# Graph attention on one core: loads in turns, a third buffer of turned x, and a new order of work in the first batch

### What does this kernel compute?

```python
Wh = jnp.einsum('bnd,od->bno', h, W)
a1, a2 = (a[:D, 0], a[D:, 0])
s1 = Wh @ a1
s2 = Wh @ a2
e = jax.nn.leaky_relu(s1[:, :, None] + s2[:, None, :], negative_slope=0.2)
e = jnp.where(adj > 0, e, NEG_INF)
attention = jax.nn.softmax(e, axis=-1)
h_prime = jnp.einsum('bij,bjd->bid', attention, Wh)
...
x = _layernorm(x + h_prime, axis=-1)
```

### What does the change do?

Six things change. The first loads are asked for as x, adjacency, x, adjacency instead of four of x and then four of adjacency. Turned x has three buffers instead of two. In the first batch TensorE turns the first code pair after tile 4 (before: after 5) and the second after tile 11 (before: after 10). VectorE makes its two masks ahead of tile 0 and after tile 1 (before: after 2 and 4), and the fold and pack of the third pair come behind the last weight quad instead of ahead of it. ScalarE makes the masks of quads 5 and 6 behind tile 15 (before: after 14 and 15). In all groups the weights take their per-neighbour factor from the words themselves, and its copy to cq by VectorE goes.

```diff
--- before.py
+++ after.py
@@ -80,6 +80,7 @@
     STEPS = B * NT
     GROUPS = B * GN
     XS = 3
+    XT = 3
     assert GN == 4 and NT == 4 * TQ and GR == 512
 
     xf = x.rearrange("b n d -> (b n) d")
@@ -109,13 +110,12 @@
         xg = sb("xg", [P, XS, R, D])
         xr = sb("xr", [P, 2, R, D])
         wt_hl = sb("wt_hl", [P, 2, KB, NM], F16)
-        xT = sb("xT", [P, 2, 2, KB, P], F16)
+        xT = sb("xT", [P, XT, 2, KB, P], F16)
         yb = sb("yb", [P, 2, R, D])
         dj = sb("dj", [P, 2])
         qc = sb("qc", [P, STEPS, 2])
         words = sb("words", [P, STEPS, 2])
         down = sb("down", [P, 4, 2])
-        cq = sb("cq", [P, 2, TQ])
         rd = sb("rd", [P, 2])
         st = sb("st", [P, 2, 6])
         mv = sb("mv", [P, 2, R, 2])
@@ -301,8 +301,7 @@
 
             for X in range(4):
                 load_x(X)
-            for c in range(4):
-                load_quad(0, c, 0)
+                load_quad(0, X, 0)
             load_x(4)
             for c in range(3):
                 load_quad(1, c, c + 1)
@@ -435,11 +434,12 @@
                     mm = pe.transpose(ps_x[n % 2][:, kb * P:(kb + 1) * P], home[:, n % R, kb * P:(kb + 1) * P], ident[:])
                 mm.then_inc(xT_ps, 1)
 
-            def project(i):
-
+            def project(n):
+
+                i = n % 2
                 for kb in range(KB):
                     for xp, wp in PARTS:
-                        mm = pe.matmul(ps_w[i][:, 0:NM], xT[:, i, xp, kb, :], wt_hl[:, wp, kb, :],
+                        mm = pe.matmul(ps_w[i][:, 0:NM], xT[:, n % XT, xp, kb, :], wt_hl[:, wp, kb, :],
                                        start=(kb == 0 and xp + wp == 0), stop=(kb == KB - 1 and wp == 1))
                 mm.then_inc(wh_ps, 1)
 
@@ -471,15 +471,16 @@
                     if n + 2 <= NT:
                         x_tile(n + 2)
                     wait(pe, lo_ok, n - 1)
-                    project(n % 2)
+                    project(n)
+                    if n == 4:
+                        code_pair(0, 0, 0)
                     if n == 5:
 
                         pe.wait_ge(words_ok, 1)
                         for i in range(TQ):
                             mm = pe.transpose(acc[0][:, i * P:(i + 1) * P], words[:, i, 0:1].broadcast_to([P, P]), ident[:])
                         mm.then_inc(row_ps, 1)
-                        code_pair(0, 0, 0)
-                    if n == 10:
+                    if n == 11:
                         code_pair(1, 1, 2)
 
             first_batch()
@@ -498,7 +499,7 @@
                     if at.proj:
 
                         pe.wait_ge(lo_ok, n - 1)
-                        project(c % 2)
+                        project(n)
                     wait(pe, y_ok, s - 1 + U0)
                     for q in range(4):
                         if s == 0 and q == 3:
@@ -561,8 +562,8 @@
             def x_high(n):
 
                 act.wait_ge(xT_ps, n + 1)
-                wait(act, wh_ps, n - 1)
-                nc.scalar.activation(xT[:, n % 2, 0], ps_x[n % 2][:, 0:KB * P].rearrange("p (k o) -> p k o", k=KB),
+                wait(act, wh_ps, n - XT + 1)
+                nc.scalar.activation(xT[:, n % XT, 0], ps_x[n % 2][:, 0:KB * P].rearrange("p (k o) -> p k o", k=KB),
                                      ACT.Copy, scale=XW_SCALE).then_inc(xT_hi_ok, 1)
 
             def values(n):
@@ -627,8 +628,10 @@
                         nc.scalar.activation(s1r[:, 0], acc[0][:], ACT.Copy).then_inc(s1_in[0], 16)
                     if n in (8, 12):
                         store_row(n // 4 - 1)
-                    if n in (5, 8, 12, 14, 15):
-                        mask_quad((5, 8, 12, 14, 15).index(n) + 2)
+                    if n in (5, 8, 12):
+                        mask_quad((5, 8, 12).index(n) + 2)
+                mask_quad(5)
+                mask_quad(6)
 
             first_batch()
 
@@ -696,9 +699,9 @@
             def x_low(n):
 
                 dve.wait_ge(xT_hi_ok, n + 1)
-                nc.vector.scalar_tensor_tensor(out=xT[:, n % 2, 1],
+                nc.vector.scalar_tensor_tensor(out=xT[:, n % XT, 1],
                                                in0=ps_x[n % 2][:, 0:KB * P].rearrange("p (k o) -> p k o", k=KB),
-                                               scalar=XW_SCALE, in1=xT[:, n % 2, 0],
+                                               scalar=XW_SCALE, in1=xT[:, n % XT, 0],
                                                op0=ALU.mult, op1=ALU.subtract).then_inc(xT_ok, 1)
 
             def value_low(n):
@@ -797,50 +800,42 @@
                                                        ALU.logical_shift_right, ALU.bitwise_and)
                 last.then_inc(edges_ok, 1)
 
-            def neighbours(c, first):
-
+            def weights(c, m, slot, first):
+
+                wait(dve, edges_ok, m + 1)
                 wait(dve, words_ok, first + c + 1)
-                return link(nc.vector.tensor_scalar(cq[:, c % 2], words[:, bass.ds((first + c) * TQ, TQ), 1],
-                                                    1.0, None, ALU.mult))
-
-            def weights(c, m, slot, quad):
-
-                wait(dve, edges_ok, m + 1)
-                wait(dve, dve_chain, quad)
                 for j in range(TQ):
                     last = nc.vector.scalar_tensor_tensor(out=w[:, slot, c * TQ + j], in0=s1r[:, slot],
-                                                          scalar=cq[:, c % 2, j:j + 1],
+                                                          scalar=words[:, (first + c) * TQ + j, 1:2],
                                                           in1=edge_bytes[:, j * GR:(j + 1) * GR],
                                                           op0=ALU.max, op1=ALU.mult)
                 last.then_inc(w_ok, 1)
 
             def first_quad(q):
 
-                quad = neighbours(q, 0)
                 unpack(q, q // 2, q)
                 dve.wait_ge(s1_in[0], 16)
-                weights(q, q, 0, quad)
+                weights(q, q, 0, 0)
 
             def first_batch():
 
+                first_mask(0)
                 for n in range(NT):
                     if n + 2 <= NT:
                         x_low(n + 2)
                     value_low(n)
+                    if n == 1:
+                        first_mask(1)
                     if n == 2:
-                        first_mask(0)
-                    if n == 4:
-                        first_mask(1)
                         fold(0, 0)
                         pack(0, 0)
                     if n == 9:
                         fold(1, 1)
                         pack(1, 1)
-                    if n == 15:
-                        fold(2, 0)
-                        pack(2, 0)
                     if n in (5, 8, 12, 15):
                         first_quad((5, 8, 12, 15).index(n))
+                fold(2, 0)
+                pack(2, 0)
 
             first_batch()
 
@@ -861,7 +856,6 @@
                     if rows.on:
                         rows.residual()
                     if at.split:
-                        quad = neighbours(c, (at.G + 1) // GN * GN)
                         unpack(c, at.G * 2 + 2 + c // 2, m)
                     if rows.on:
                         rows.moments()
@@ -871,7 +865,7 @@
                         if c == 0:
 
                             wait(dve, s1_in[1 - gpar], 32 * b + 16 * gp + 16 * ((gpar + 1) // 2) + 16)
-                        weights(c, m, 1 - gpar, quad)
+                        weights(c, m, 1 - gpar, (at.G + 1) // GN * GN)
                     if at.proj:
                         value_low(n)
```

### Where does the old version spend its time?

How to read it: one execution, slowest core, us unless ns; L and a number is a source line. 1 busy time by engine, 2 the same in 40 slices (tenths; PEclk the granted TensorE clock), 3 DMA queues, 4 the chain that set the end, 5 groups by cost and what they waited for, 6 DMA issues and landing times.

```text
span 849.8 us, 19474 instructions
## 1 busy us (share of the span) xinstructions
PE 822.0 (97%) x7314; PEld 722.2 (85%) x7314; DVE 769.8 (91%) x2012; ACT 538.6 (63%) x776; POOL 161.1 (19%) x582
## 2 busy tenths in 40 slices
PE   6589999999999999999999999999999999999996
PEld 4478888888888888888888888888888888888885
DVE  4889999999999999989999999999999999999972
ACT  5677666676676666666766766666667667665411
POOL 0001212112121121121121121211211211112221
PEclk9899999999999999999999999999999999999999
DMA  9699999999899999999999899999999999899300
GB/s 313 204 214 319 274 226 207 251 275 260 206 231 232 240 262 263 228 204 238 240 269 258 247 233 214 226 247 274 258 220 232 211 247 238 242 239 233 120 26 26
DMA packets 139999, 194.28 MB, mean 229 GB/s; under 512 B 20992, under 2 KB 70400, under 8 KB 139904
## 3 DMA queue, kind: packets, MB, share of 16 engines
q1 hardware_dynamic: 106640, 176.18, 81.7%
q10 hardware_dynamic: 33264, 16.84, 7.2%
HBM read 176.16 MB, written 16.84 MB: 227 GB/s over the span
## 4 chain that ended last, share of the span: by engine, by line
PE 92%; DMA 2%; DVE 1%; ACT 0%; issue 0%; SPq 0%; ACTq 0%
PE acc L451 27%; PE acc L452 26%; PE acc L450 26%; PE ps_w L442 9%; PE ps_x L435 3%; DMA xr<-in_x 2%; PE ps_c L460 2%; DVE w L811 0%; ACT mask L594 0%; DVE ps_e L796 0%; DVE mask L774 0%; SPq L293 0%; DVE yb L739 0%; DVE code L782 0%; DVE in_range L890 0%
## 5 line engine op out<-in xcount | busy, mean ns | idle before, releaser
L451 PE MATMUL acc<-v,w 128*128 128x257 f16 x2048 | 562.6, 275 | 0.0
L450 PE MATMUL acc<-v,w 128*128 128x257 f16 x2048 | 558.2, 273 | 0.4 <-DVE w L811 0.4
L452 PE MATMUL acc<-v,w 128*128 128x257 f16 x2048 | 556.1, 272 | 0.0
L811 DVE SCALAR_TENSOR_TENSOR w<-s1r,cq,ps_e 128x512 f32<-128x512 f32 x512 | 346.3, 737 | 0.7 <-issue 0.2
L594 ACT ACTIVATE mask<-adj_q,consts 128x2048 uint8<-128x2048 int32 x126 | 327.1, 2596 | 6.7 <-DMA adj_q<-in_adj 4.1
L450 PEld LDWEIGHTS acc<-v,w 128*128 128x128 f16 x2048 | 198.3, 97 | 30.9 <-DVE w L811 0.7
L452 PEld LDWEIGHTS acc<-v,w 128*128 128x128 f16 x2048 | 201.9, 99 | 26.3
L451 PEld LDWEIGHTS acc<-v,w 128*128 128x128 f16 x2048 | 199.0, 97 | 25.7
L611 ACT ACTIVATE yb<-yb,nb,rs 128x256 f32<-128x256 f32 x128 | 76.9, 601 | 131.2 <-POOL nb L405 131.2
L565 ACT ACTIVATE xT<-ps_x 128x256 f16<-128x256 f32 x128 | 49.1, 384 | 132.8 <-PE ps_x L435 121.3
L398 POOL TENSOR_TENSOR ve<-mv,consts 128x1 f32<-128x1 f32 x128 | 24.6, 192 | 510.8 <-DVE mv L751 510.8
(11 more groups left out here) (63 smaller groups left out, 382.6 us busy)
## 6 DMA issues: line engine op xcount, KB each, us to landing
adj_q<-in_adj SPq DMA_DIRECT2D x128, 1024.0 KB, 11.8
xr<-in_x SPq DMA_DIRECT2D x33, 512.0 KB, 15.4
out_y<-yb ACTq DMA_DIRECT2D x32, 512.0 KB
xg<-in_x SPq DMA_DIRECT2D x31, 512.0 KB, 10.2
s1r<-s_rows SPq DMA_DIRECT2D x31, 256.0 KB, 9.4
s_rows<-words ACTq DMA_DIRECT2D x31, 2.0 KB
w_sb<-in_L_gnn_W SPq DMA_DIRECT2D x1, 256.0 KB, 2.9
a_sb<-in_L_gnn_a SPq DMA_DIRECT2D x1, 2.0 KB, 2.6
```

The source lines that it names most:

```text
L450: pe.matmul(out, w_half[:, gpar, t, HIGH, rows], v[:, par, t, HI, 0:DV], start=(t == 0), stop=False)
L451: pe.matmul(out, w_half[:, gpar, t, HIGH, rows], v[:, par, t, LO, 0:DV], start=False, stop=False)
L452: mm = pe.matmul(out, w_half[:, gpar, t, LOW, rows], v[:, par, t, HI, 0:DV], start=False, stop=(t == NT - 1))
L811: last = nc.vector.scalar_tensor_tensor(out=w[:, slot, c * TQ + j], in0=s1r[:, slot], scalar=cq[:, c % 2, j:j + 1], in1=edge_bytes[:, j * ...
```

### How fast was the old version?

| | before |
|---|---|
| median of 3 runs | 852.57 us (850.53 to 855.06) |
| profiled execution, time / span | 851.57 us / 849.8 us |
| TensorE busy | 822.0 us (97%) |
| VectorE busy | 769.8 us (91%) |
| ScalarE busy | 538.6 us (63%) |
| share of TensorE in the chain that ended last | 92% |
| aggregation, three lines of 2048 matmuls each | 562.6, 558.2 and 556.1 us busy |

### Did it help?

Change in run time: +0.29%.

| | before | changed |
|---|---|---|
| median of 20 runs | 852.01 us (850.39 to 855.06) | 854.31 us (849.86 to 857.41) |
| ratio to before, 95% interval | | 1.0029 (1.0016 to 1.0041) |
| profiled execution, span | 849.8 us | 853.6 us |

The changed kernel is slower by 0.3%, 2.3 us; 848.2 us was forecast. Its 20 runs spread wider than those before, and the two that were profiled took 855.43 us (changed) and 851.57 us (before), so the traces differ by 3.8 us where the medians differ by 2.3. Busy times of the page of the changed kernel (busy us, share, instructions) show the work that went: TensorE does the same 7314 matmuls, VectorE 128 instructions and 8.2 us less.

The account below looks back on a forecast made before the run. Bound: VectorE's work ahead of aggregation, then TensorE from 70 us. Idle 3.1 + 2.9 us plus three copies of 0.16 us gave a 6.5 us ceiling; two thirds, 4.4 us, taken: 848.2 us, range 844 to 852.5.

Parts of the forecast that it names:

- the change can only pull forward the moment at which aggregation starts: Before the steady groups: the only possible gain is an earlier start of aggregation, 47.87 us in the kernel before.
- 4.4 us of 6.5: VectorE's work ahead of aggregation: ceiling of 6.5 us, two thirds taken because the chains TensorE to ScalarE to VectorE stay.
- two idle stretches of VectorE: VectorE idle 3.1 us in 10 to 15 us and 2.9 us in 35 to 40 us, counted as fillable.
- three copies: Copies of factors on VectorE ahead of aggregation, 0.16 us each, counted in the ceiling.
- the copies of factors are worth nothing in the steady groups: From 70 us TensorE is always busy and does not wait for VectorE, so dropping these copies there gains nothing.
- the way to the other side: Strongest path to slower: steady groups start short of data, gain lost and 3 to 4 us added, 856 us; slower 0.08.
- the first row's round trip to memory: Row of scores stored at 28.14 and read back at 38.72 us; might not move, with second-group masks and adjacency behind it.
- two late masks: ScalarE's masks of quads 5 and 6, now behind tile 15, might hold up their loads; part of the 856 us case.

Follow-up runs that it names:

- run 5423: Not a label of a run: "run" is a verb here; the kernel before and the changed kernel each execute 5423 matmuls from 200 to 800 us.

### Why was the prediction wrong?

The forecast was 848.2 us (844 to 852.5) and faster; 854.31 us was measured, 0.3% slower than before. The main cause is one that it did not look for: the rows of x that group 0 adds as a residual arrive late, because a faster ScalarE asked for the store of the second row of scores ahead of the reading back of the first. With that store alone moved one tile later the kernel took 0.9969 (0.9957 to 0.9980) of the time before, 849.44 us.

- **The step that failed: "the change can only pull forward the moment at which aggregation starts".** It does, from 47.87 to 45.68 us, and the forecast took the end for as much earlier. But VectorE works in order: the residual of the first row tile, which needs these rows, stands ahead of the unpacking that TensorE's next code pair waits for. In the kernel before, the rows came at 59.5 us and were waited for 0.8 us: the wait was already on the path, and with the rows landing no earlier, whatever was gained ahead of it could only lengthen it. In the changed kernel the rows came at 61.7 us, VectorE stood 3.4 us and TensorE 4.8. With the rows asked for at 24.3 us instead of 41.1 neither engine waited there and the kernel took 849.76 us, 0.9973 (0.9956 to 0.9989) of before. The chain that ended last in the kernel before names this transfer (start us, us):

```profile
42.99 16.48 DMA xr<-in_x
```

- **Why they came later, not only no earlier.** The store of the second row moved from 39.27 to 37.42 us, and so from behind the read of the first row to ahead of it. In the five traces in which the rows were asked for at their usual place, they took 19.4 and 20.6 us to land with the store ahead of that read, and 14.2, 14.6 and 16.5 us with it behind. That the place of the store matters is shown; how it makes the rows late is not. It is 2 KB in 512 words, and where its landing could be read, with the rows asked for early, it took 9.2 us. In the five microseconds from 40 us the transfers moved 84 GB/s instead of 196, and 265 with the store at 41.9 us. But with the later store they moved 108 from 50 to 55 us, so the slow stretch only changed its place, and in the changed kernel the small packets had all run before the loads were asked for. The Trainium skill says under "DMA: Bandwidth & Descriptors", section Queues, rings and completion order, that the queues of the two issuing engines are rings on the same 16 engines. The traces agree in that moving a store asked for by ScalarE changed the rate of loads asked for by the other queue, 84 against 265 GB/s from 40 to 45 us. The Trainium skill says under "DMA: Bandwidth & Descriptors", in the table of section Specifications, that transfers under 512 B are read-modify-writes; no run here shows that.
- **The term that was mis-sized: 4.4 us of 6.5.** The forecast counted two idle stretches of VectorE and three copies, 6.5 us, and took 4.4 of them. The start of aggregation came 2.19 us earlier. The two stretches gave 1.74 and 1.83 us, 3.6 in all, but between 30 and 35 us VectorE now stood 1.9 us more. ScalarE was early at the store of the first row and stood in its issue for 3.6 us instead of 1.3, to 29.8 us in place of 29.4; the next mask waited for that, and all that had been gained up to there was given back. With the mask ahead of that store and the residual rows early, aggregation started at 43.96 us, 3.9 us earlier than before, and the kernel took 847.62 us, 0.9955 (0.9939 to 0.9970): the size forecast was about right for a kernel with neither obstacle.
- **A cost that it left out: the clock.** After TensorE's 4.8 us of standing the granted clock was 0.50 from 64 to 67 us, against 1.00 before, and matmuls came 0.21 us apart instead of 0.11, the rate of the lower level of 1.2 GHz. After a wait of 3.5 us, in the kernel with its late masks put back, it stayed at 1.00. From the code pair at which TensorE stood to the end of the span the changed kernel took 790.3 us; the kernel before and all six edited kernels took 788.6 to 788.7. Of the 3.8 us between the spans 2.15 are the later code pair, and the rest, 1.65, is this.
- **Right: the copies of factors are worth nothing in the steady groups.** TensorE is busy in the whole of each stretch from 70 us in both kernels, and from 200 to 800 us (sum of three windows) both run 5423 matmuls, while VectorE's busy time falls from 566.0 to 559.6 us. The 788.7 us from that code pair to the end with the copies, against 788.6 to 788.7 without them, say the same.
- **Half right, and in part luck: the way to the other side.** The forecast gave 0.08 to slower, by way of the first row's round trip to memory that might not move and of two late masks, with 856 us. The round trip did not move (read back at 39.16 us against 38.72), and the rows that came late are asked for behind it. But the masks behind tile 15, which it blamed beside it, are not shown to hold up loads by themselves: with the rows early, putting them back gave 849.82 us against 849.76. That 856 lies near 854.31 is in part luck, since the store of the second row and the clock are not in it.

Open: with only the late masks put back the kernel took 850.39 us, 0.9989 of before against 1.0029, though its trace still showed TensorE standing 3.5 us. So in the changed kernel as it stands the masks do count, and since they are worth nothing once the rows are early, they count by way of this wait. Between the two traces the spans differ by 3.5 us; 1.87 are the earlier code pair (61.39 us against 63.26) and the rest is the clock, which did not fall. Why the rows came at 59.9 us there is not settled, nor how the place of a store of small words changes when loads land.

### What carries over to other kernels?

Before counting idle time ahead of a stage as gain, find the next thing that the stage will wait for, and when it was asked for: a wait of 0.8 us on a load that does not move is a wall, not a remnant. An engine that gets faster also issues its transfers earlier, and transfers of two queues can change places: here one store of small words, put behind the read and two large loads, took the kernel from 1.0029 to 0.9969 of the time before. Where an engine both computes and asks for transfers, put the work that others wait for ahead of the request.

### What was not expected of the hardware?

- A store of 2 KB in 512 words, asked for by ScalarE, took 9.2 us to land. Asked for at 37.4 us, ahead of the read and the large loads, it left 84 GB/s in the 5 us from 40 us; asked for at 41.9 us, 265 GB/s there and 108 from 50 to 55 us.
- The store of a row landed long after its packets had run. In the kernel before, no transfer ran from 35 to 40 us (0 GB/s), and yet the store of the first row, issued at 28.1 us, was waited for until 38.7.
- Its issue held ScalarE for 1.3 to 3.6 us while the first loads were still coming in: over these kernels the store of the first row was issued between 25.7 and 28.1 us and ended between 29.2 and 30.8 us. Later ones took 0.4 us.
